# Statistics a batch ahead, expert weights by lane, gathers from the table, and a reordered start of attention

## What was changed

Four groups of edits, in the order of the stages:

1. `x_in` gets four buffers, all loaded at the start, and later loads run four batches ahead. VectorE's order becomes `stats(0)`, then for each b `stats(b + 1)`, `norm(b)`, `take_logits(b - 2)`. The loops of SP and VectorE in this stage are written out.
2. The host lays out Wg and Wu together as [lane, expert, half, gate or up, F] and Wd as [lane, expert, D]. A chunk is then two transfers in place of nine, with 8 KB and 4 KB in one run per lane in place of runs of 512 bytes and 1 KB.
3. Gathers take their offsets straight from `table`: the copy and the wait for it go. The mask rows are made and stored one batch in every three pairs: by GpSimd after pair 12 + 3b, by SP after the store of pair 8 + 3b. Both loops are written out.
4. Attention's constants are made in the shared stage, in tensors of their own. The first stack is loaded in halves of two head pairs, with the selector rows ahead of it. SP's queue is reordered: `top_rows(1)` now stands ahead of the loads of constants and v of batch 1, and of `load_stack(1, 1)`.

```diff
@@ route: sync
-            for i in range(2):
-                sp.dma_start(x_in[i][:], one(x_tok[i:i + 1])).then_inc(x_here[i], 16)
...
+            for b in range(XR):
+                sp.dma_start(x_in[b][:], one(x_tok[b:b + 1])).then_inc(x_here[b], 16)
+            for b in range(B):
+                sp.wait_ge(xn_ready, b + 1)
+                sp.dma_start(one(xn_tok[b:b + 1]), xn[b % 2][:]).then_inc(xn_stored[b % 2], 16)
+                if b + XR < B:
+                    sp.dma_start(x_in[b % XR][:], one(x_tok[b + XR:b + XR + 1])).then_inc(x_here[b % XR], 16)
@@ route: vector
-            for b in range(LAG):
-                stats(b, b // 2, b % 2)
-                norm(b, b // 2, b % 2, True)
-            with dve.Fori(1, HB) as h:
-                for i in range(2):
-                    stats(2 * h + i, h, i)
-                    norm(2 * h + i, h, i, False)
-                    take_logits(2 * h + i - LAG, i)
+            stats(0)
+            for b in range(B):
+                if b + 1 < B:
+                    stats(b + 1)
+                norm(b)
+                if b >= LAG:
+                    take_logits(b - LAG, b % 2)
@@ shared: gpsimd, ahead of its other work
+            nc.gpsimd.memset(keep["select"][:], 1.0).then_inc(select_made, 1)
+            nc.gpsimd.memset(keep["minus"][:], -1.0)
+            pool.wait_ge(select_made, 1)
+            nc.gpsimd.affine_select(out=keep["select"][:], in_=keep["select"][:], compare_op=ALU.is_equal, fill=0.0,
+                                    base=0, pattern=[[1, M], [0, sh.BS]], channel_multiplier=-1)
@@ experts: sync
+    ROWS_MADE, ROWS_STORED, ROWS_EVERY = 12, 8, 3
-                for e in range(WC):
-                    for g, w in enumerate((dram["Wg"], dram["Wu"])):
-                        sp.dma_start(w_in[i][:, e, :, g, :],
-                                     w[c * WC + e].rearrange("(k p) f -> p k f", p=P)).then_inc(w_here[i], 16)
-                sp.dma_start(wd_in[i][:], dram["Wd"][experts].rearrange("e f d -> f e d")).then_inc(w_here[i], 16)
-
-            choice.sync(sp)
+                sp.dma_start(w_in[i][:], dram["Wgu"][:, experts]).then_inc(w_here[i], 16)
+                sp.dma_start(wd_in[i][:], dram["Wd"][:, experts]).then_inc(w_here[i], 16)
+
+            for p in range(PAIRS):
+                sp.wait_ge(y_ready, p + 1)
+                sp.dma_start(dram["y"][2 * P * p:2 * P * (p + 1), :].rearrange("(u p) d -> p u d", p=P),
+                             y[p % 2][:]).then_inc(y_stored[p % 2], 16)
+                b, rest = divmod(p - ROWS_STORED, ROWS_EVERY)
+                if rest == 0 and 0 <= b < sh.B:
+                    choice.sync(sp, b)
@@ experts: gpsimd
-                nc.gpsimd.tensor_copy(stage[i][:], table[:, bass.ds(2 * p, 2)]).then_inc(staged, 1)
-                pool.wait_ge(staged, 1)
-                pool.sem_clear(staged)
...
+                        in_offset=bass.IndirectOffsetOnAxis(ap=table[:, tile:tile + 1], axis=0)).then_inc(
+                            xg_here[p % U], 16)
+                b, rest = divmod(p - ROWS_MADE, ROWS_EVERY)
+                if rest == 0 and 0 <= b < sh.B:
+                    choice.gpsimd(pool, b)
@@ attention: sync (load_half takes j and n: which of its four head pairs)
-            load_stack(0, 0)
-            sp.wait_ge(consts, 3)
-            load_consts(0)
+            load_select(0)
+            for q in range(2):
+                for r in range(2):
+                    load_half(0, 0, r, 2 * q, 2)
+            load_minus(0)
             load_v(0)
             load_stack(0, 1)
             top_rows(0)
-            load_consts(1)
-            load_v(1)
             load_stack(1, 0)
-            load_stack(1, 1)
             for u in range(U):
                 b, q = u // Q, u % Q
                 if u + 1 < U:
                     top_rows(u + 1)
+                if u == 0:
+                    load_select(1)
+                    load_minus(1)
+                    load_v(1)
+                if u == 1:
+                    load_stack(1, 1)
@@ attention: tensor
                     if b < 2 and q == 0:
-                        pe.wait_ge(const_rows[b], 16 * 4)
+                        pe.wait_ge(const_rows[b], 16 * 2)
+                elif k == 8:
+                    pe.wait_ge(second_here, LOADS)
```

More of the change, by code:

```diff
@@ L77, in sem @@
             return ctx.enter_context(nc.semaphore(name))
-        x_in = [sb(f"x_in{i}", [P, TB, D]) for i in range(2)]
+        XR = 4
+        x_in = [sb(f"x_in{i}", [P, TB, D]) for i in range(XR)]
         xn = [sb(f"xn{i}", [P, TB, D]) for i in range(2)]
@@ L121, in phase_route @@
         counts_in_psum = sem("counts_in_psum")
-        x_here = [sem(f"x_here{i}") for i in range(2)]
+        x_here = [sem(f"x_here{i}") for i in range(XR)]
         xn_stored = [sem(f"xn_stored{i}") for i in range(2)]
@@ L952, in phase_experts @@
         table = keep["table"]
-        stage = [sb(f"stage{i}", [P, 2], I32) for i in range(U)]
         xg = [sb(f"xg{i}", [P, 2, D]) for i in range(U)]
@@ L1249, in phase_attention @@
         ps_w = ps("ps_w", [P, N])
[L1251 removed]
+        const_rows, minus_rows = ([sem(f"{n}_rows{i}") for i in range(2)] for n in ("const", "minus"))
+        second_here = sem("second_here")
         stack_here = [[sem(f"stack_here{i}{g}") for g in range(KD)] for i in range(2)]
@@ L1278, in _, with load_half @@
         def _(sp):
-            def load_half(b, g, r):
+            def load_half(b, g, r, j=0, n=4):
                 i = b % 2
-                here = stack_here[i][g]
-                pairs = slice(4 * g, 4 * g + 4)
-                q, k = (dram["qk"][s, b, g].rearrange("x (d r j) n -> r x d (j n)", r=2, j=4)[r] for s in range(2))
-                rows = lambda s, at, n: f32(stack[s][i][64 * r + at:64 * r + at + n, pairs, :]).rearrange("p j n -> p (j n)")
+                here = second_here if j else stack_here[i][g]
+                pairs = slice(4 * g + j, 4 * g + j + n)
+                q, k = (dram["qk"][s, b, g].rearrange("x (d r j) n -> r x d j n", r=2, j=4)[r, :, :, j:j + n] for s in range(2))
+                rows = lambda s, at, n: f32(stack[s][i][64 * r + at:64 * r + at + n, pairs, :])
                 sp.dma_start(rows(0, 0, HD), q[0]).then_inc(here, 16)
@@ L1690, in build @@
         keep["eye"] = sb("eye", [P, sh.M])
+        keep["select"] = sb("select", [sh.M, sh.N])
+        keep["minus"] = sb("minus", [2, sh.N])
         with ExitStack() as inner:
```

109 lines of the change are left out of this document (42 added, 67 removed).

## The computation

```
xn  = (x - mean) / sqrt(var + 1e-5)
attention: q, k, v = xn @ qkv_w.T, 16 heads of 16; blocks of 64 tokens;
           a query block keeps its best key block by mean score, and its own;
           softmax over the kept keys; @ v; @ proj_w.T + proj_b
ffn:       shared = silu(xn @ Sg) * (xn @ Su) @ Sd
           probs = softmax(xn @ Wr); the two largest of 16 experts per token
           routed = sum over both of prob_e * (silu(xn @ Wg[e]) * (xn @ Wu[e]) @ Wd[e])
```

## Baseline

| | us |
|---|---|
| median of three runs | 1650.51 (1649.66 to 1651.83) |
| the profiled execution's own time | 1654.31 |
| its span in the trace | 1652.6 |

### Profiler output for the unedited kernel

One profiled execution on the slowest core, in us unless ns is written; L12 is line 12 of the kernel. 1 busy time (PEld: TensorE's weight loads), 2 busy tenths in 40 slices (PEclk: granted clock), 3 DMA queues, 4 the chain that ended last, 5 costly groups with the idle time before them and its releaser, 6 DMA issues.

```text
span 1652.6 us, 26277 instructions
## 1 busy us (share of the span) xinstructions
PE 1391.0 (84%) x8792; PEld 831.3 (50%) x8793; DVE 1192.3 (72%) x1655; ACT 850.3 (51%) x1199; POOL 555.3 (34%) x600
## 2 busy tenths in 40 slices
PE   5741999999975699987349999999999999999996
PEld 2310888888875688886113333333343333343333
DVE  5766777777764355554438898888888988988882
ACT  2211333333323455554027777777777777777774
POOL 2100222222223666663003343333333333433450
PEclk9975999999995899999569999999999999999999
DMA  5612555555556555556774656565556565566510
GB/s 173 188 46 73 179 179 178 179 179 178 179 192 202 161 164 163 165 152 129 102 117 93 131 115 136 114 128 126 125 120 135 115 131 123 121 127 137 110 59 26
DMA packets 137076, 225.18 MB, mean 136 GB/s; under 512 B 17496, under 2 KB 98520, under 8 KB 130328
## 3 DMA queue, kind: packets, MB, share of 16 engines
q1 hardware_dynamic: 123928, 188.29, 44.5%
q0 software_dynamic: 13056, 35.67, 8.8%
HBM read 132.01 MB, written 90.18 MB: 134 GB/s over the span
## 4 chain that ended last, share of the span: by engine, by line
PE 43%; ACT 5%; DMA 2%; SPq 2%; DVE 1%; issue 1%; DVEq 0%; ACTq 0%
PE at_ps_pv L1566 15%; PE at_ring L1554 11%; PE at_ring L1541 9%; ACT at_pt L1417 4%; PE at_ps_w L469 3%; PE at_ps_w L1584 2%; DMA at_stack<-at_top_part 1%; PE at_ps_w L1594 1%; DMA at_stack<-at_o_unit 1%; PE at_ps_w L1577 1%; DVE at_top L1464 1%; SPq L1302 0%; SPq L1322 0%; SPq L1324 0%; SPq L1285 0%
## 5 line engine op out<-in xcount | busy, mean ns | idle before, releaser
L1464 DVE TENSOR_REDUCE at_top<-at_ring 128x2 f32<-128x1024 f32 x512 | 622.5, 1221 | 120.3 <-PE at_ring L1541 113.4
L1417 ACT ACTIVATE at_pt<-at_ring 128x1024 f32<-128x1024 f32 x512 | 511.1, 1026 | 238.4 <-PE at_ring L1554 238.3
L1554 PE MATMUL at_ring<-at_stack 58*128 58x512 f32 x1024 | 251.0, 496 | 37.7 <-DMA at_stack<-at_top_part 21.6
L1566 PE MATMUL at_ps_pv<-at_pt,at_vx 128*32 128x512 f32 x2048 | 275.3, 610 | 3.9 <-ACT at_pt L1417 2.0
L1541 PE MATMUL at_ring<-at_stack 56*128 56x512 f32 x1024 | 232.8, 452 | 41.5 <-DMA at_stack<-at_o_unit 26.2
L1554 PEld LDWEIGHTS at_ring<-at_stack 58*128 58x128 f32 x1024 | 95.8, 185 | 269.7 <-issue 138.0
L1375 POOL COPY at_vx<-at_v_raw 128x256 f32<-128x256 f32 x64 | 25.2, 396 | 496.2 <-PE at_ps_pv L1566 473.3
L1541 PEld LDWEIGHTS at_ring<-at_stack 56*128 56x128 f32 x1024 | 99.6, 190 | 138.8 <-ACT at_pt L1417 85.5
L1023 POOL DMA_INDIRECT ex_xg<-scratch_xn,ex_stage x144 | 141.4, 982 | 81.2 <-POOL ex_stage L1017 57.5
L1384 POOL DMA_INDIRECT at_yg<-scratch_y,at_stage x128 | 122.7, 959 | 39.8 <-issue 31.1
L469 PE MATMUL sh_ps_gu<-sh_xh,sh_w_part 128*128 128x512 f32 x256 | 85.0, 403 | 38.7 <-DVE sh_xl L664 38.7
(11 more groups left out here) (187 smaller groups left out, 2310.1 us busy)
## 6 DMA issues: line engine op xcount, KB each, us to landing
scratch_qk<-sh_qk_part SPq DMA_DIRECT2D x128, 256.0 KB, 2.4
at_stack<-scratch_qk SPq DMA_DIRECT2D x128, 256.0 KB
scratch_y<-ex_y SPq DMA_DIRECT2D x72, 256.0 KB
at_stack<-scratch_qk SPq DMA_DIRECT2D x128, 128.0 KB
x_in<-in_x SPq DMA_DIRECT2D x16, 512.0 KB, 4.7
scratch_xn<-xn SPq DMA_DIRECT2D x16, 512.0 KB, 3.2
sh_part<-in_x SPq DMA_DIRECT2D x16, 512.0 KB, 4.2
scratch_v<-sh_v_out SPq DMA_DIRECT2D x16, 512.0 KB, 3.4
```

Of the source, the lines that this page charges most:

```text
L1417: nc.scalar.activation(pt[t][:, pi], ring[place["st", k] % RING][:], ACT.Exp, scale=float(HD) ** -0.5).then_inc(exp_ready, 1)
L1464: v.tensor_reduce(top[u % 2][:].rearrange("p (r c) -> p r c", r=2)[:, :, 4 * pi + t], ring[place["s", k] % RING][:], AX, ALU.max).then_inc ...
L1554: last = nc.tensor.matmul(ring[place["st", k] % RING][:, r, :], stack[1][b % 2][rows, 2 * q + pi, t * P:(t + 1) * P], stack[0][b % 2][rows ...
L1566: last = nc.tensor.matmul(ps_pv[32 * i:32 * i + 32, :], vx[:, t, 4 * (u % Q) + i, :], pt[t][:, i % 2, i // 2, :], start=(t == 0), stop=(t ...
```

## A guess before measuring

TensorE was taken as the bound from 859 us on, with holes before it at attention's start and in the experts stage. Terms 1.2 - 8 - 21 - 27 = -54.8 us took 1650.51 to 1595.7 us, range 1584 to 1613.

## On the chip

The edit saved 2.7% of the run time.

The changed kernel takes 1606.12 us (median of 8 runs, 1602.87 to 1609.42) against 1650.41 us before (8 runs, 1649.16 to 1651.83): ratio 0.9732, 95% interval 0.9719 to 0.9744, 44.3 us less. Forecast were 54.8 us less, 1595.7, within 1584 to 1613.

What follows compares the result with a forecast made beforehand.

Steps and rivals of the forecast that it cites:

- the sign that the prediction set itself: Attention: the forecast is wrong if any of the first four units waits long for its row maxima.
- What bounds it: Holes at attention's start, the weights' wait and the gather waits; VectorE's 19.1 us idle in route may cost nothing.
- Route, +1.2: Route stage: second batch's statistics delay the first normalisation, shifting TensorE's unchanged 5.21 us loop by +1.2 us.
- Weights, -8: Experts stage: step 1 comes 31.8 us after the first weight issue instead of 41.3, counted as -8 us.
- Pairs, -21: Experts stage: steps 1 to 71 run at TensorE's 3.13 us each without gather waits, -21 us.
- Attention's start, -27: From T0, SP's first attention issue: second unit starts at T0 + 47.7 instead of T0 + 76.3, -27 us after allowances.
- All of SP's transfers are served in order by one queue, so a place in the queue is bytes ahead of it: Attention's start: at 137 GB/s, 4.25 MB ahead of top_rows(0) make it land at T0 + 33 to 34.
- the stall moves: Attention's start: slower queue, top_rows(1), (2) and (3) each some us late; 10 us of gain lost, 1606 us; chance 0.14.
- The other reading of the weights: Weights: transfers reach line rate from 512 bytes, so only issue time is saved, -3 instead of -8, 1601 us.
- The rule on how many engines a transfer takes: Attention's queue: as many engines as divide the outermost dimension; 8 selector rows use eight; price 6.5 us, already counted.

Runs made afterwards that it cites:

- experiment 1: Changed kernel with the whole route stage of the kernel before put back: 1603.97 us, ratio 0.9725.
- 11: The kernel of 10 with the first batch normalised before the second batch's statistics, statistics ahead from then on: 1599.11 us, ratio 0.9689.
- experiment 5: Changed kernel with two weight transfers a chunk kept, but from a host layout with rows of 512 B and 1 KB: 1612.90 us, ratio 0.9777.
- experiment 6: Changed kernel, gathers straight from the table, but all 16 mask rows made behind the fourth pair and stored ahead of y: 1614.05 us, ratio 0.9784.
- experiment 2: Changed kernel with the whole attention stage of the kernel before: 1623.54 us, ratio 0.9847; its mark is the sixth unit's transpose of the maxima.
- experiment 8: Changed kernel with the first half of batch 1's operands issued behind top_rows(1) instead of behind top_rows(0): 1611.13 us, ratio 0.9772.
- experiment 9: Changed kernel with batch 0's second half loaded in two quarters and top_rows(0) issued between them: 1604.11 us, ratio 0.9723.
- 10: Changed kernel with the first eight attention units' transfers issued in quarters and halves by due time: 1600.75 us, ratio 0.9702.

## Afterwards

### Why the prediction came out as it did

The sum said 54.8 us; the profiles give 51.0, the medians 44.3 and 47.5. The time lies in the range, and 10.4 us above the forecast. By the sign that the prediction set itself, a long wait for its row maxima in one of the first four units, its account of attention's start is wrong: the first unit waits 8.9 us and the fourth 4.1.

- **What bounds it**: right in the three places named, and right that VectorE's idle time in the route stage costs nothing (experiment 1).
- **Route, +1.2**: TensorE's period stayed 5.2 us, and the start moved by 0.88 us against before, 1.1 to 1.4 against experiments 1 and 11. Right, though the profile's last transposes, 1.2 us sooner, seem to say the opposite: that is the clock of one batch.
- **Weights, -8**: 8.9 from first issue to step 1; undone alone it is 6.9 there and 10.2 in the time. Right in size. I had not said which half of the edit gives it. What I expected in experiment 5, that issues do, is wrong: the rows' length gives 4.9 of 6.9 us.
- **Pairs, -21**: 19.4. The pace of 3.13 us is right where no mask row is made: 3.12 in steps 10 to 70 of experiment 6, 3.11 in the last ten of after (one step in four lasts 3.5 in every kernel). While the rows are spread over the pairs it is 3.19, and over all 70 steps 3.17; the sum had no term for that. The mechanism was told as two separate gains; but the two together cost more than their sum, as 8.8 and 1.1 against 18.2 show.
- **Attention's start, -27**: 20.8 by the trace (118.0 - 97.2), 20.0 by experiment 2. Here the step failed that says "All of SP's transfers are served in order by one queue, so a place in the queue is bytes ahead of it". It held for 24 of 32 rows of `top_rows(0)`, gone by T0 + 35.5 where I said 33 to 34 for all. The last 8 went by T0 + 38.4, and TensorE started at 40.5. So the second unit began at 805.01 = T0 + 53.4 in place of 47.7, 5.7 us late: nearly all of the 6.2 us that the term falls short. And `top_rows(3)`, forecast for T0 + 73.5, came at 81.4, behind 1.70 MB whose issues had ended only 5 us before its own, and cost a wait of 4.1 us. From the second unit to the mark of experiment 2 it is 43.8 us after and 41.7 before, 2.1 us lost where 1.6 had been left: the kernel before lost some 1.7 us there itself, in a unit that took 13.7 us, with the clock at 0.50 behind the stall, where its next ones take 12, a cost that the sum had not named. The forecast of bytes gives no room for a tail that comes late with hardly any traffic ahead of it (experiment 8). This is the rival "the stall moves" in part: it had charged 10 us to `top_rows(1)` to (3), which cost some 4, and none to the tail of `top_rows(0)`. That its 1606 is the time measured is chance.
- **The balance of the profiles**: attention 6.2 and pairs 1.6 us short of the forecast, weights 0.9 over it, and up to the first weight issue 3.0 us won (487.56 to 484.56) where 1.2 were to be lost. 1.7 of these 4.2 us are the batch at half clock in the profile of before; from the last transposes to the first weight issue it is another 1.8, where nothing was changed but two fills and a select. It is no gain of the change: that stretch lasts 393.17 us in the profile of after and 394.95 in that of before, and anything between 392.8 and 395.2 in the others, which all have after's shared stage. Both are luck. Some 1.1 us are left over in the last pairs and in attention's steady part.
- **What stays open**: between profiles and medians lie another 3.5 to 6.7 us, with runs that spread over 6.5 us after and 2.7 before. The batch at half clock can make 1.7 of that; the rest was not found.

The other reading of the weights, by which only the number of issues counts, would have had -3. Experiment 5 gives 2.0 us for the issues alone, but 8.9 us came, and 4.9 of them with the longer rows. The rule on how many engines a transfer takes, which the prediction draws from the Trainium skill's page "DMA: Bandwidth & Descriptors", stands there in the section "Why a DMA increments its semaphore by 16 and not by 1".

### What to carry to other kernels

In a queue served in order, count at each small transfer that an engine waits for how many bytes stand ahead, unit by unit, and not at the first only: 8 us won at the first unit were worth nothing by themselves (experiment 9). With the later lines short as well (10) they lasted to the eighth unit in the profile, though the medians do not show it clearly. An engine whose turn is as long as the bound's own step can't make up for any delay, so two costs on it were worth 1 and 9 us alone and 18 together. Idle time of an engine outside the loop was worth nothing here, and the fill of the deeper pipeline cost 0.9 to 1.4 us at the start. A long stall can cost more than its length, as the clock may be lower behind it: 0.50 for 9 us here. And the same code differs by some 2 us from one execution to the next in a stage of 394 us, so a small term should not be read from two single profiles.

### What the hardware showed that I had not expected

- The 32 packets of four small transfers, issued together behind 4.25 MB, go up to 5 us apart: 24 by T0 + 35.5, the last 8 by T0 + 38.4, and TensorE starts at 40.5. In experiment 8 the last 8 are late too (T0 + 36.3), with 0.03 MB moved in the us in which they begin. So the last packet and not the mean rate sets the wait.
- With rows of 512 B and 1 KB, in two transfers, a chunk of 1.57 MB is there 9.0 us after its issue; with rows of 8 and 4 KB, 6.7. The DMA engines are equally busy (0.85 and 0.86) and move 246 and 284 GB/s.
- TensorE's clock falls from 1.00 to 0.50 within one batch of the route stage in some executions and not in others, in seven of eleven profiles with the same route stage, and costs 1.7 us there.
- A wait on GpSimd for its own copy takes 0.77 us in a loop that clears the semaphore, 0.27 in a written-out one that counts.
